# The last batch's code rounding and copy in two halves, its smoothing on VectorE, and a new order of steps in the FFN tail

### What is the reference?

```python
x = x + tanh(g_xattn[1]) * L1_xattn(layernorm(x), ctx)      # attention over 128 context rows per batch
h = layernorm(x).astype(bf16)
qg, sg = dynamic_quant(h, inv_gate)      # xs = h*inv; scale = max|xs|/127 per row; q = clip(round(xs/scale))
qu, su = dynamic_quant(h, inv_up)
gate = (qg @ w_gate.T) * sg * s_wgate;  up = (qu @ w_up.T) * su * s_wup      # 1024 -> 512
inter = clip(silu(gate) * up, -10, 10).astype(bf16)
qi, si = dynamic_quant(inter, inv_inter)
x = x + tanh(g_ffn[1]) * (qi @ w_down.T) * si * s_wdown                      # 512 -> 1024
```

### What was edited?

For batch 3 alone, the rounding of the intermediate's codes and the copy of the turned codes are done in two halves of 256 columns, the two halves turned into two PSUM banks, and the down product waits for each half. The multiplication by `ii_bc` of batch 3 moves from GpSimd to VectorE. The lists of steps after the last projection are in another order on all four compute engines. Other batches' instructions are the same.

```diff
 "tensor":
-project.167-175 turn3.2 project.176-191 turn_u.0 turn_g.0 scores1.2 gate.0 turn_probs1.2 turn3.3 pv1.2 scores1.3 up.0
-turn_u.1 turn_probs1.3 turn_g.1 pv1.3 gate.1 turn_inter.0 down.0 up.1 turn_g.2 turn_u.2 gate.2 up.2 turn_g.3 turn_u.3
-gate.3 up.3 turn_inter.1 down.1 turn_inter.2 down.2 turn_inter.3 down.3
+project.167-175 turn3.2 project.176-191 turn_g.0 turn_u.0 scores1.2 gate.0 turn_probs1.2 turn3.3 pv1.2 up.0 scores1.3
+turn_g.1 turn_probs1.3 pv1.3 gate.1 turn_u.1 turn_inter.0 down.0 up.1 turn_g.2 turn_u.2 gate.2 up.2 turn_g.3 turn_u.3
+gate.3 up.3 turn_inter.1-2 down.1-2 turn_inter.3 down.3
 "vector":
-turn_probs1.1 weights.21 pv1.1 weights.22 scales.0 weights.23 halve.0 codes.1 scales.1 scores1.2 turn_probs1.2 gate.0
-pv1.2 scores1.3 halve.1 silu.0 turn_probs1.3 scale_i.0 pv1.3 codes.2 gate.1 scales.2 down.0 codes.3 scales.3 gate.2
-silu.1-2 scale_i.1 gate.3 scale_i.2 silu.3 down.1 scale_i.3 down.2-3
+turn_probs1.1 weights.21 pv1.1 weights.22 scales.0 weights.23 codes.1 scales.1 scores1.2 turn_probs1.2 gate.0 halve.0
+pv1.2 halve.1 silu.0 scores1.3 turn_probs1.3 scale_i.0 pv1.3 codes.2 scales.2 gate.1 down.0 codes.3 scales.3 gate.2
+silu.1-2 gate.3 scale_i.1-2 silu.3 down.1 scale_i.3 down.2-3
 "scalar":
-mean4.1 project.167 project.175 weights.23 norm4.1 turn3.2 project.183 scale_g.0 scale_u.0 project.191 turn_u.0
-turn_g.0 scale_g.1 scores1.2 turn_probs1.2 turn3.3 gate.0 scale_u.1 mean4.2 scores1.3 turn_probs1.3 norm4.2 turn_u.1
-turn_g.1 scale_i.0 mean4.3 turn_inter.0 norm4.3 scale_g.2 scale_u.2 turn_g.2 turn_u.2 gate.1 scale_g.3 gate.2
-scale_u.3 turn_g.3 turn_u.3 scale_i.1 gate.3 turn_inter.1 scale_i.2 turn_inter.2 scale_i.3 turn_inter.3
+mean4.1 project.167 project.175 weights.23 norm4.1 turn3.2 project.183 scale_g.0 scale_u.0 project.191 turn_g.0
+turn_u.0 scores1.2 scale_u.1 turn_probs1.2 turn3.3 scale_g.1 gate.0 mean4.2 scores1.3 turn_probs1.3 norm4.2 turn_g.1
+scale_i.0 mean4.3 turn_inter.0 norm4.3 turn_u.1 gate.1 scale_g.2 scale_u.2 turn_g.2 turn_u.2 scale_g.3 scale_u.3
+gate.2 turn_g.3 turn_u.3 gate.3 scale_i.1-2 turn_inter.1-2 scale_i.3 turn_inter.3
 "gpsimd":
-load_ffn.2 var3.3 var4.0 codes.0 var4.1 codes.1 gate.0 var4.2 silu.0 codes.2 var4.3 gate.1 codes.3 down.0 gate.2
-silu.1-2 gate.3 silu.3 down.1-2
+load_ffn.2 var3.3 var4.0 codes.0 var4.1 codes.1 gate.0 var4.2 silu.0 codes.2 var4.3 codes.3 gate.1 down.0 gate.2
+silu.1-2 gate.3 down.1-2
...
+IN_HALVES = (3,)
+SMOOTH_ON_VECTOR = (3,)
...
+        def half_bank(b, h, dt=I16):
+            return ffn_bank[b][h].bitcast(dt)[:, 0:2 * P]
...
             def round_i(b):
                 act.wait_ge(rs_i.sem, rs_i.at(b))
+                if b in IN_HALVES:
+                    for h in range(2):
+                        cols = slice(h * I // 2, (h + 1) * I // 2)
+                        nc.scalar.activation(xs_i[b][:, cols], xs_i[b][:, cols], ACT.Identity, bias=ROUND, scale=rscale_i[b]).then_inc(half_rounded.sem, 1)
+                    return
...
             def inter_T(b):
+                if b in IN_HALVES:
+                    for h in range(2):
+                        cols = slice(h * I // 2, (h + 1) * I // 2)
+                        act.wait_ge(half_turned.sem, half_turned.at(IN_HALVES.index(b), h + 1))
+                        nc.scalar.activation(qiT_flat[b][:, cols], half_bank(b, h), ACT.Identity, bias=-BIAS16).then_inc(half_copied.sem, 1)
+                    return
...
             def turn_inter(b):
+                if b in IN_HALVES:
+                    for k in range(KI):
+                        if k % 2 == 0:
+                            pe.wait_ge(half_rounded.sem, half_rounded.at(IN_HALVES.index(b), k // 2 + 1))
+                        ins = nc.tensor.transpose(half_bank(b, k // 2, BF16)[:, k % 2 * P:(k % 2 + 1) * P], inter_bits[b][:, k * P:(k + 1) * P], ident16[:, :])
+                        if k % 2:
+                            ins.then_inc(half_turned.sem, 1)
+                    return
...
             def down_mm(b):
...
                     for k in range(KI):
+                        if b in IN_HALVES and h == 0 and k % 2 == 0:
+                            pe.wait_ge(half_copied.sem, half_copied.at(IN_HALVES.index(b), k // 2 + 1))
...
-                nc.vector.tensor_scalar(inter[b], gate[b], SWIGLU_LIMIT, -SWIGLU_LIMIT, ALU.min, ALU.max).then_inc(inter_done.sem, 1)
+                clamped = nc.vector.tensor_scalar(inter[b], gate[b], SWIGLU_LIMIT, -SWIGLU_LIMIT, ALU.min, ALU.max)
+                if b not in SMOOTH_ON_VECTOR:
+                    clamped.then_inc(inter_done.sem, 1)
+                    return
+                link(clamped)
+                nc.vector.tensor_tensor(xs_i[b], inter[b], ii_bc[:, :], ALU.mult).then_inc(smoothed_on_vector, 1)
...
             def find_scale_i(b):
-                v.wait_ge(xs_i_done.sem, xs_i_done.at(b))
+                if b in SMOOTH_ON_VECTOR:
+                    v.wait_ge(smoothed_on_vector, SMOOTH_ON_VECTOR.index(b) + 1)
+                else:
+                    v.wait_ge(xs_i_done.sem, xs_i_done.at(POOL_SMOOTH.index(b)))
```

More of the change, by code:

```diff
@@ L286, in flamingo_gated_two_layers @@
         xs_g_done, rs_gu, rs_i, xs_u_done, xs_i_done = (event(n) for n in ("xs_g_done", "rs_gu", "rs_i", "xs_u_done", "xs_i_done"))
+        smoothed_on_vector = sem("smoothed_on_vector")
+        half_rounded, half_turned, half_copied = event("half_rounded", 2), event("half_turned", 2), event("half_copied", 2)
         rounded_g, rounded_u, rounded_i = event("rounded_g"), event("rounded_u"), event("rounded_i")
@@ L292, in flamingo_gated_two_layers @@
         out_stored = sem("out_stored")
+        WHOLE = [b for b in range(NB) if b not in IN_HALVES]
+        POOL_SMOOTH = [b for b in range(NB) if b not in SMOOTH_ON_VECTOR]
+        def half_bank(b, h, dt=I16):
+            return ffn_bank[b][h].bitcast(dt)[:, 0:2 * P]
         def g_part(i):
@@ L442, in smooth_inter @@
             def smooth_inter(b):
-                pool.wait_ge(inter_done.sem, inter_done.at(b))
+                pool.wait_ge(inter_done.sem, inter_done.at(POOL_SMOOTH.index(b)))
                 if b == 0:
@@ L589, in round_i @@
                 act.wait_ge(rs_i.sem, rs_i.at(b))
+                if b in IN_HALVES:
[3 more added lines that the diff above has]
+                    return
                 nc.scalar.activation(xs_i[b], xs_i[b], ACT.Identity, bias=ROUND, scale=rscale_i[b]).then_inc(rounded_i.sem, 1)
             def inter_T(b):
-                act.wait_ge(turned["qi"].sem, turned["qi"].at(b))
+                if b in IN_HALVES:
[4 more added lines that the diff above has]
+                    return
+                act.wait_ge(turned["qi"].sem, turned["qi"].at(WHOLE.index(b)))
                 nc.scalar.activation(qiT_flat[b], ffn_bank[b][0].bitcast(I16)[:, 0:I], ACT.Identity,
@@ L815, in turn_inter @@
             def turn_inter(b):
-                pe.wait_ge(rounded_i.sem, rounded_i.at(b))
+                if b in IN_HALVES:
[6 more added lines that the diff above has]
+                    return
+                pe.wait_ge(rounded_i.sem, rounded_i.at(WHOLE.index(b)))
                 turn_bits(inter_bits[b], KI, ffn_bank[b][0], turned["qi"])
             def down_mm(b):
-                pe.wait_ge(copied["qi"].sem, copied["qi"].at(b))
+                if b not in IN_HALVES:
+                    pe.wait_ge(copied["qi"].sem, copied["qi"].at(WHOLE.index(b)))
                 if b == 0:
```

### What does the profiler show before the change?

The page is one execution under the profiler, slowest core; times in us unless marked ns, Lnnn a source line. Parts: engine busy times, 40 slices in busy tenths (PEclk is TensorE's granted clock), DMA queues, the critical chain, the costliest instruction groups (busy, mean ns, idle before and its releaser), DMA issues.

```text
span 192.8 us, 3057 instructions; the slowest of 8 cores (190.5 to 192.8 us)
## 1 busy us (share of the span) xinstructions
PE 177.8 (92%) x1172; PEld 150.0 (78%) x1172; DVE 131.3 (68%) x224; ACT 110.8 (57%) x194; POOL 54.5 (28%) x65
## 2 busy tenths in 40 slices
PE   7499999999999999999999999999999987887780
PEld 7378788898889878999999999999999763444330
DVE  0369567767784684764656545549999478999864
ACT  4265471575358419615366556466598869777530
POOL 2000160114007813000015000114060236978490
PEclk9969999999999999999999999999999999999998
DMA  6898999761630069256698697999000000020025
GB/s 91 210 316 280 279 277 312 289 247 14 262 111 0 3 123 202 92 121 208 236 141 222 98 204 161 250 249 309 9 2 2 3 0 0 2 109 3 0 112 214
DMA packets 12590, 27.76 MB, mean 144 GB/s; under 512 B 1696, under 2 KB 4768, under 8 KB 12576
## 3 DMA queue, kind: packets, MB, share of 16 engines
q1 hardware_dynamic: 9968, 24.43, 41.6%
q0 software_dynamic: 2608, 3.15, 11.0%
HBM read 28.62 MB, written 2.10 MB: 159 GB/s over the span
## 4 chain that ended last, share of the span: by engine, by line
PE 79%; DVE 11%; DMA 4%; ACT 3%; issue 1%; POOL 1%; SPq 0%; DVEq 0%
PE kg L652 15%; PE kg L658 15%; PE kg L655 15%; PE single L717 4%; PE single L684 4%; PE double L800 4%; DMA w_raw<-in_w_chunks_dram 4%; PE double L664 3%; PE double L758 3%; DVE sm L992 3%; DVE kT_room L1000 2%; PE double L696 2%; PE single L664 2%; PE double L698 2%; PE double L697 2%; PE double L826 2%
## 5 line engine op out<-in xcount | busy, mean ns | idle before, releaser
L652 PE MATMUL kg<-kT_parts,w_parts 128*128 128x256 f32 x128 | 37.2, 291 | 0.0
L658 PE MATMUL kg<-kT_parts,w_parts 128*128 128x256 f32 x128 | 36.2, 283 | 0.0
L655 PE MATMUL kg<-kT_parts,w_parts 128*128 128x256 f32 x128 | 36.2, 283 | 0.0
L854 DVE TENSOR_TENSOR w_parts<-w_raw,w_parts 128x1024 fp32r<-128x1024 f32 x22 | 28.2, 1281 | 11.4 <-ACT w_parts L490 11.3
L652 PE MATMUL kg<-ctxT_parts,w_parts 128*128 128x512 f32 x64 | 27.0, 423 | 2.8 <-ACT w_parts L468 2.8
L658 PE MATMUL kg<-ctxT_parts,w_parts 128*128 128x512 f32 x64 | 25.7, 401 | 0.0
L655 PE MATMUL kg<-ctxT_parts,w_parts 128*128 128x512 f32 x64 | 25.6, 400 | 0.0
L490 ACT ACTIVATE w_parts<-w_raw 128x1024 fp32r<-128x1024 f32 x22 | 23.2, 1053 | 4.1 <-PE kg L658 3.9
L401 POOL TENSOR_SCALAR var_eps<-sq_sum 128x1 f32<-128x1 f32 x12 | 2.8, 237 | 79.2 <-ACT deviations L552 79.1
L655 PEld LDWEIGHTS kg<-kT_parts,w_parts 128*128 128x128 f32 x128 | 24.5, 191 | 0.2
L652 PEld LDWEIGHTS kg<-kT_parts,w_parts 128*128 128x128 f32 x128 | 24.5, 191 | 0.2
(11 more groups left out here) (195 smaller groups left out, 373.4 us busy)
## 6 DMA issues: line engine op xcount, KB each, us to landing
w_raw<-in_w_chunks_dram SPq DMA_DIRECT2D x22, 512.0 KB, 6.8
ctxT_raw<-in_ctx_T_dram SPq DMA_DIRECT2D x8, 256.0 KB, 8.3
xs<-in_x_dram SPq DMA_DIRECT2D x4, 512.0 KB, 14.0
ctx_raw<-in_ctx_dram SPq DMA_DIRECT2D x4, 512.0 KB, 8.1
out_dram<-xs SPq DMA_DIRECT2D x8, 256.0 KB, 2.1
w_raw<-in_w_chunks_dram SPq DMA_DIRECT2D x4, 256.0 KB, 8.0
ctx_raw<-in_w_gate_T_dram POOLq DMA_DIRECT2D x1, 1024.0 KB, 11.6
wuT<-in_w_up_T_dram POOLq DMA_DIRECT2D x1, 1024.0 KB, 21.1
```

The lines of the kernel that those rows point to most:

```text
L652: nc.tensor.matmul(bank, w_hi[:, i % 2, k, :], of_hi, start=(k == 0), stop=False)
L655: nc.tensor.matmul(bank, w_hi[:, i % 2, k, :], of_lo, start=False, stop=False)
L658: ins = nc.tensor.matmul(bank, w_lo[:, i % 2, k, :], of_hi, start=False, stop=(k == KD - 1))
L854: nc.vector.tensor_tensor(w_lo[:, i % 2, :, :].rearrange("p k m -> p (k m)"), w_raw[:, i % RAW, :], w_hi[:, i % 2, :, :].rearrange("p k m ...
```

### How long did it take before?

| | before |
|---|---|
| median of 3 runs | 194.2 us (193.31 to 195.77) |
| profiled execution, its own time | 194.77 us |
| its span, slowest core | 192.8 us (cores 190.5 to 192.8) |
| busy share of the span: TensorE, VectorE, ScalarE, GpSimd | 92%, 68%, 57%, 28% |
| busy in 160 to 170 us: TensorE, VectorE, ScalarE, GpSimd | 7.62, 9.83, 8.33, 7.72 us |
| busy in 170 to 180 us | 8.52, 9.26, 7.17, 7.52 us |
| busy in 180 to 193 us | 6.32, 8.44, 3.04, 6.15 us |

### Did it help?

The edit cost 1.2% of the run time.

The changed kernel takes 196.46 us (median of 4 runs, 195.72 to 198.11) against 194.14 us for the kernel before in the same comparison. The ratio is 1.0115 with a 95% interval of 1.0062 to 1.0169: slower, by 1.2 to 3.3 us. It lies within 2%.

The account below looks back on a forecast made before the run. No engine alone bounds the end: VectorE is nearly full from 160 to 172 us, then batch 3 runs alone. +3.3 - 1.1 gives about +2 us, taken as +1.4 for absorbed waits: 195.6 us, range 193.2 to 197.2 us.

Parts of the forecast that it names:

- later starts: After the last projection, the new order of steps was to give back +3.3 us through delays along batch 3's chain.
- local savings: In batch 3's last chain, smoothing on VectorE and the halves together were to take off about 1.1 us.
- two causes that did not come true: Before batch 3's gate product: x3 starting about 0.6 us later, and ScalarE's later codes, copies and tanh adding 0.5 us.
- x3 of batch 3: With up.0 ahead of scores1.3, scores and attention product wait 1.9 us longer; x3 starts about 0.6 us later.
- ScalarE's later codes and copies: Batch 1's later codes and copies, and batch 2's tanh before batch 3's copy, delay batch 3's gate product 0.5 us.
- both scale searches of batches 1 and 2: On VectorE ahead of batch 3's silu, about 1.1 us each, costing some 0.8 us more.
- the scaling of batch 1's down product: Both turns before down.1 make this 1.40 us scaling late, ahead of batch 3's scale search: up to 1.4 us.
- smoothing on VectorE: Batch 3's multiplication by `ii_bc` was to cost about 0.7 us on VectorE instead of 1.17 us on GpSimd.
- the halves: Batch 3's first turn starts after about 0.4 of 0.72 us rounding; turn, copy and product overlap, saving 0.6 us.

Follow-up runs that it names:

- the old last steps: Changed kernel with old last steps on TensorE, VectorE, ScalarE (batch 1's scale search before batch 3's gate scaling, its down product before batch 2's turn); ratio 1.0104.
- the local edits alone: Halves and VectorE smoothing for batch 3 put into the kernel before, with its old order of steps on all engines; ratio 0.9985, tail 44.24 us.

### Why was the prediction right in its time, and wrong in most of its steps?

The forecast was 195.6 us, in a range of 193.2 to 197.2 us, with 0.91 for within 2%; measured were 196.46 us. It said slower by a little, for a sum of later starts of about +3.3 us less 1.1 us of local savings, cut from +2.2 to +1.4 us by judgement. Measured were +2.3 us in all and +1.57 us in the part after the last projection. That this came out so close is in part luck: batch 3's gate product was to start 1.1 us later by two causes that did not come true, and started 0.94 us later by one that was not in the sum; and behind it costs and savings were both put too high.

The main cause of the slowdown is the new order of GpSimd's steps, by which GpSimd holds VectorE at a bad moment (the shared port pair of the last section). GpSimd scales batch 1's gate only after smoothing batch 3's input codes, so its adds of batch 0's output end at 172.96 us in the trace, over VectorE's small multiplication in batch 3's scale search. That instruction takes 1.26 us instead of 0.17, and batch 3's gate product, on which the end hangs, starts 0.94 us later. With these adds cut to 8 columns (the rest of batch 0's output left out) the instruction took 0.17 us and the part after the last projection 44.56 us instead of 45.66 (before the change 44.09); with the full adds and only the gate scaling of batch 1 back in its old place, on GpSimd and VectorE, it took 44.68 us, and the whole time went from 1.0115 of the kernel before to 1.0026.

Times in the list are counted from the first turn of FFN codes after the last projection, where they are not said to be in the trace.

- That x3 of batch 3 (the attention's result added by VectorE, from which batch 3's FFN starts) begins about 0.6 us later: wrong. It started 0.05 us earlier. The scores came later (their exp at 11.43 instead of 10.06 us), but the attention product before x3 only 0.34 us later, at 12.96 instead of 12.62. And before the change x3, at 14.72 us, had not waited for that product, which was done at 14.26 us, but for VectorE's scale search of batch 0 (its reciprocal at 14.64); with the second product of batch 0 ahead of the scores this search is done earlier (reciprocal at 14.17), and x3 starts as soon as the attention product ends, at 14.67.
- That ScalarE's later codes and copies put 0.5 us before batch 3's gate product: the wrong mechanism. ScalarE's rounding is 3.67 us ahead of that product in both kernels. The +0.94 us came from VectorE being held by GpSimd, which the prediction never considered.
- That both scale searches of batches 1 and 2 ahead of batch 3's silu cost 0.8 us: right in kind, about half in size. Silu started 4.58 us after the gate product instead of 4.15: +0.43 us. There was a second collision in this stretch, VectorE's first silu instruction of batch 2 with 1.68 us instead of 0.68 beside GpSimd's smoothing, but it did not decide this: with batch 0's adds cut to 8 columns that instruction took 0.68 us, and silu still started 4.57 us after the gate product, behind the searches, 0.53 us after GpSimd was done. Putting the old last steps back into the changed kernel made the part after the last projection 0.44 us longer, so this was no place to win the loss back.
- That the scaling of batch 1's down product comes late and in front of batch 3's scale search, up to 1.4 us: right in kind, about half in size. From the start of silu to the search it is 3.96 us instead of 3.22: +0.74 us. With the new order alone and the old code it was 3.96 us too, since VectorE had to wait for that product until 183.61 us in the trace, when it used to scale it under GpSimd's smoothing.
- That smoothing on VectorE saves 0.5 us: wrong. The instruction is shorter (0.69 against 1.17 us), but with the new order the scale search started at 39.30 us with it and at 39.28 us without it. With the old order it even came 0.66 us later (37.85 instead of 37.19 us), since two engines had worked side by side and now one did both, one after the other.
- That the halves save 0.6 us: right, 0.54 us in the changed kernel.

The four differences of the changed kernel, +0.94, +0.43, +0.74 and -0.54 us, make up the 1.57 us of the part after the last projection. By runs, from 44.09 us before, it adds up as follows: +0.15 us with the local edits alone (+0.66 and -0.54 us, and 0.03 us behind the down product); +0.44 us more with the new order but the gate scaling of batch 1 in its old place (44.68 us); +0.98 us more with that moved too (45.66 us). The whole time differs by 2.3 us with an interval from 1.2 to 3.3 us, and this part by 1.57 us. Whether the rest is more than the scatter of the stretch ahead of it, which ends 142.9 to 146.2 us into the span of the cores of one execution, stays open.

### What carries over to other kernels?

When steps are moved between VectorE and GpSimd, or a GpSimd step is moved in time, look at what VectorE issues in that window: a tiny instruction on the critical path can be held for a whole GpSimd instruction. A schedule with the two engines busy side by side may be free of this by a margin of hundredths of a microsecond (here the adds ended at 171.96 us, where the multiplication started), and an order found by adding up durations has no term for it. And a shorter instruction on a fuller engine is no gain if the old, longer one ran beside something that now comes one after the other with it (here 0.69 instead of 1.17 us, and nothing won).

### What did the runs show of the hardware?

- A VectorE multiplication of a 128x2 f32 tile took 0.17 us alone and 1.26 us when it came just behind the start of a GpSimd add of two 128x512 f32 tiles at 171.7 us; it ended with the add (172.98 and 172.96 us). All eight cores of the changed kernel show 1.25 or 1.26 us. The Trainium skill, "SBUF — State Buffer", section "Who interferes with whom", describes this: VectorE, in instructions of which a `tensor_scalar` like this can be one, and GpSimd share a port pair, whoever issues first has it for its whole instruction, and the other is blocked until then. The traces agree.
- The same instruction on a 128x1 tile was not held: 0.15 us at 181.18 us, in the middle of GpSimd's scaling of batch 3 from 180.09 to 181.36 us. So it was for all eight such instructions that came while GpSimd was busy on the slowest cores of the two kernels, 0.15 us each. I had not expected a difference between one and two columns; no run changed the width alone.
- A reduction of 128x2048 f32 ran beside the adds unchanged, 2.29 us. The same section says that on this chip a reduction never contends, and the trace agrees.
- Two-input instructions are held as well, by who comes first. VectorE's first silu step of batch 2 began at 175.96 us, 0.03 us after GpSimd's smoothing, and took 1.68 us; before the change it began ahead of GpSimd's (174.91 against 175.07 us), took 0.68, and GpSimd's took 1.54 instead of 1.16 us. A shift of 0.19 us between the engines turned around which of them paid.
